# Neighbour stage in another order, with its transposes written as fp32 products with the identity

## The edit

Order: on VectorE `mask` of a tile moves from the end of its step to the next one, between the searches and the merge; on GpSimd the first half of the addition waits for the bars of the tile before (`barred`) instead of its mask, the second for the doubts of its own tile; on TensorE and ScalarE groups of transposes, the scores' second half, the spread of the inverse, the sum and their copies change places. The maximum is taken with its sign turned, so `negate_top` goes away and the exponential has a scale of -1. The copy of y goes from VectorE to ScalarE. The transposes, `nc.tensor.transpose`, become `nc.tensor.matmul` with the identity.

```diff
--- before.py
+++ after.py
@@ -662,7 +662,6 @@
         masked = enter(nc.sbuf_tensor("masked", [P, RING, N], FP32))
         scores = enter(nc.sbuf_tensor("scores", [P, 2, N], FP32))
         turned_sb = enter(nc.sbuf_tensor("turned_sb", [P, 2, TILES, P], FP32))
-        top = enter(nc.sbuf_tensor("top", [P, 1], FP32))
         minus_top = enter(nc.sbuf_tensor("minus_top", [P, RING], FP32))
         total = enter(nc.sbuf_tensor("total", [P, RING], FP32))
         found = enter(nc.sbuf_tensor("found", [P, 2, PARTS, H8], FP32))
@@ -707,11 +706,11 @@
         doubt_ready = enter(nc.semaphore("a_doubt"))
         doubts_made = enter(nc.semaphore("a_doubts_made"))
         doubts_in = enter(nc.semaphore("a_doubts_in"))
+        barred = enter(nc.semaphore("a_barred"))
         masked_ready = enter(nc.semaphore("a_masked"))
         inverse_ready = enter(nc.semaphore("a_inverse"))
         inverse_made = enter(nc.semaphore("a_inverse_made"))
         inverse_in = enter(nc.semaphore("a_inverse_in"))
-        top_ready = enter(nc.semaphore("a_top"))
         exp_ready = enter(nc.semaphore("a_exp"))
         turned = enter(nc.semaphore("a_turned"))
         turned_in = enter(nc.semaphore("a_turned_in"))
@@ -812,9 +811,11 @@
 
                 pool.wait_ge(rises_ready, t.count(1, 1))
                 if passed is not None:
-                    pool.wait_ge(masked_ready, passed.count(1, MASKED_FREE + 1))
+                    pool.wait_ge(barred, passed.count(1, 1))
                 width = POOL_COLS // 2
                 for k in range(2):
+                    if k == 1:
+                        pool.wait_ge(doubts_in, t.count(1, 1))
                     m = masked[:, t.ring, k * width:(k + 1) * width]
                     nc.gpsimd.tensor_tensor(m, m, shares[:, t.half, k * width:(k + 1) * width], ALU.add).then_inc(logits_ready, 1)
 
@@ -867,8 +868,8 @@
                 for u in range(min(GROUP, TILES - g * GROUP)):
                     j = g * GROUP + u
                     width = min(P, N - j * P)
-                    last = nc.tensor.transpose(ps[0:width, bank + u * P:bank + (u + 1) * P],
-                                               masked[:, t.ring, j * P:j * P + width], ident[:])
+                    last = nc.tensor.matmul(ps[0:width, bank + u * P:bank + (u + 1) * P],
+                                               masked[:, t.ring, j * P:j * P + width], ident[:], start=True, stop=True)
                 last.then_inc(turned, 1)
 
             def spread_inverse(t):
@@ -912,22 +913,23 @@
                     turn(older, 6)
                 if past:
                     turn(past, 0)
+                    turn(past, 1)
+                if tile(Y_LAG) and tile(Y_LAG).ends_group():
+                    convolve_1x1(tile(Y_LAG))
                 if here:
                     add_doubts(here)
                 if past:
-                    turn(past, 1)
+                    turn(past, 2)
+                if older:
+                    spread_inverse(older)
                 if coming:
                     score(coming, 1)
                 if past:
-                    turn(past, 2)
                     turn(past, 3)
-                if tile(Y_LAG) and tile(Y_LAG).ends_group():
-                    convolve_1x1(tile(Y_LAG))
+                if older:
+                    aggregate(older)
                 if past:
                     turn(past, 4)
-                if older:
-                    spread_inverse(older)
-                    aggregate(older)
 
             each_step(pe, body)
 
@@ -970,9 +972,15 @@
                 nc.scalar.activation(inverse_sb[:], ps[:, SUM_BANK + P:SUM_BANK + 2 * P], ACT.Copy).then_inc(inverse_in, 1)
 
             def exponentiate(t):
-                act.wait_ge(top_ready, t.count(1, 1))
-                nc.scalar.activation(masked[:, t.ring, :], masked[:, t.ring, :], ACT.Exp, bias=minus_top[:, t.ring:t.ring + 1],
+                act.wait_ge(masked_ready, t.count(1, MASKED_FREE + 1))
+                nc.scalar.activation(masked[:, t.ring, :], masked[:, t.ring, :], ACT.Exp, bias=minus_top[:, t.ring:t.ring + 1], scale=-1.0,
                                      accum_out=total[:, t.ring:t.ring + 1]).then_inc(exp_ready, 1)
+
+            def copy_y(t):
+                act.wait_ge(y_made, t.groups(FEAT_FREE + 1))
+                act.wait_ge(y_stored[t.group_par], t.same_group_par(16, 16))
+                width = t.group_at()[1]
+                nc.scalar.activation(y_sb[Y0:Y0 + C, t.group_par, 0:width], ps[Y0:Y0 + C, Y_BANK:Y_BANK + width], ACT.Copy).then_inc(y_in, 1)
 
             def copy_turned(t, g, used=None):
                 act.wait_ge(turned, t.count(T_GROUPS, g + 1))
@@ -987,23 +995,25 @@
                 coming, past, older = tile(-1), tile(3), tile(SUM_LAG)
                 if older:
                     copy_turned(older, 6)
+                if tile(COPY_LAG) and tile(COPY_LAG).ends_group():
+                    copy_y(tile(COPY_LAG))
                 if coming:
                     copy_scores(coming, 0, tile(1))
                 if past:
                     copy_turned(past, 0, tile(5))
-                    copy_turned(past, 1)
                 if coming:
                     if coming.c == 0:
                         begin_batch(coming)
                     rise(coming, tile(RING - 1))
                 if past:
-                    copy_turned(past, 2)
+                    copy_turned(past, 1)
+                if older:
+                    copy_inverse(older, tile(SUM_LAG + 1))
                 if coming:
                     copy_scores(coming, 1, None)
                 if past:
+                    copy_turned(past, 2)
                     copy_turned(past, 3)
-                if older:
-                    copy_inverse(older, tile(SUM_LAG + 1))
                 if tile(1):
                     exponentiate(tile(1))
                 if past:
@@ -1080,19 +1090,16 @@
 
                 low, high = scores[:, t.par, 0:POOL_COLS], scores[:, t.par, POOL_COLS:N]
                 step(nc.vector.tensor_scalar(low, low, bound[:, 0:1], 0.0, ALU.subtract, ALU.min))
-                return step(nc.vector.scalar_tensor_tensor(high, high, bound[:, 0:1], shares[:, t.half, POOL_COLS:N],
-                                                           ALU.subtract, ALU.min))
-
-            def mask(n, t):
+                nc.vector.scalar_tensor_tensor(high, high, bound[:, 0:1], shares[:, t.half, POOL_COLS:N],
+                                               ALU.subtract, ALU.min).then_inc(barred, 1)
+
+            def mask(t):
 
                 gate(dve, logits_ready, t.count(2, 2), dve_passed)
-                dve.wait_ge(chain, n)
+                gate(dve, barred, t.count(1, 1), dve_passed)
                 m = masked[:, t.ring, :]
-                nc.vector.tensor_tensor_reduce(m, m, scores[:, t.par, :], 1.0, NEVER, ALU.add, ALU.max, top[:, 0:1]).then_inc(masked_ready, 1)
-
-            def negate_top(t):
-                dve.wait_ge(masked_ready, t.count(1, MASKED_FREE + 1))
-                nc.vector.tensor_scalar(minus_top[:, t.ring:t.ring + 1], top[:], -1.0, None, ALU.mult).then_inc(top_ready, 1)
+                nc.vector.tensor_tensor_reduce(m, m, scores[:, t.par, :], -1.0, -NEVER, ALU.add, ALU.min,
+                                               minus_top[:, t.ring:t.ring + 1]).then_inc(masked_ready, 1)
 
             def invert_total(t):
                 dve.wait_ge(exp_ready, t.count(1, 1))
@@ -1107,12 +1114,6 @@
                 at = t.c % Y_TILES * P
                 nc.vector.tensor_tensor(agg[:, t.group_par, at:at + P], ps[:, SUM_BANK:SUM_BANK + P], inverse_sb[:],
                                         ALU.mult).then_inc(agg_ready, 1)
-
-            def copy_y(t):
-                dve.wait_ge(y_made, t.groups(FEAT_FREE + 1))
-                dve.wait_ge(y_stored[t.group_par], t.same_group_par(16, 16))
-                width = t.group_at()[1]
-                nc.vector.tensor_copy(y_sb[Y0:Y0 + C, t.group_par, 0:width], ps[Y0:Y0 + C, Y_BANK:Y_BANK + width]).then_inc(y_in, 1)
 
             def merge(t, n):
 
@@ -1135,13 +1136,13 @@
             def body(tile):
                 here, coming = tile(0), tile(-1)
                 if here:
-                    merge(here, search(here, 1))
+                    n = search(here, 1)
+                if tile(1):
+                    mask(tile(1))
+                if here:
+                    merge(here, n)
                 if tile(NORM_LAG):
                     normalise(tile(NORM_LAG))
-                if tile(1):
-                    negate_top(tile(1))
-                if tile(COPY_LAG) and tile(COPY_LAG).ends_group():
-                    copy_y(tile(COPY_LAG))
                 if tile(3):
                     invert_total(tile(3))
                 if here:
@@ -1150,7 +1151,7 @@
                     search(coming, 0)
                 if here:
                     settle_doubts(here)
-                    mask(bar(here), here)
```

(1 more changed line is left out.)

## The computation

```python
p = p / jnp.maximum(jnp.linalg.norm(p, axis=1, keepdims=True), 1e-12)
dist = _pairwise_distance(p)
_, nn_idx = jax.lax.top_k(-dist, K)              # K = 16
nbr = pts[bidx, nn_idx]
e = pts @ W_emb + b_emb
e_n = nbr @ W_emb + b_emb
cat = jnp.concatenate([jnp.broadcast_to(e[:, :, None, :], e_n.shape), e_n], axis=-1)
logits = jax.nn.leaky_relu(cat @ W_att + b_att, negative_slope=0.1)
attn = jax.nn.softmax(logits, axis=2)
agg = jnp.sum(nbr * attn, axis=2)
hfeat = jnp.concatenate([pts, agg], axis=-1)
y = hfeat @ W_conv + b_conv
```

## The kernel as it stood

| | |
|---|---|
| time, median of 3 (range) | 12935.22 us (12917.63 to 12935.37) |
| profiled execution: time, span | 12949.0 us, 12947.2 us |
| mean granted clock of TensorE | 0.838 |
| busy, share of the span | VectorE 86%, ScalarE 78%, TensorE 70%, GpSimd 23% |
| mask, L1091 | 3425 ns |
| one search, L1052; seven of them (timeline) | 376 ns; 2.15 us |
| copy of half the scores, L962 | 1472 ns |
| rise, L954; exponential, L974 | 2903 ns; 2935 ns |
| copy of four transposes, L983 | 555 ns |
| copy of the inverse, L970 | 296 ns |
| four transposes, L870 (timeline) | 0.63 us |

### One profiled run, no edit

How to read it: one execution, slowest core, us unless ns; L and a number is a source line. 1 busy time by engine, 2 the same in 40 slices (tenths; PEclk the granted TensorE clock), 3 DMA queues, 4 the chain that set the end, 5 groups by cost and what they waited for, 6 DMA issues and landing times. The chain is left out here.

```text
span 12947.2 us, 304970 instructions
## 1 busy us (share of the span) xinstructions
PE 9126.0 (70%) x105146; PEld 5952.5 (46%) x105146; DVE 11081.8 (86%) x24921; ACT 10096.9 (78%) x11352; POOL 2951.5 (23%) x1648
## 2 busy tenths in 40 slices
PE   2775577777777777777777777777777777767765
PEld 2664344444444444444444444444444444444443
DVE  1001599999999999999999999999999999999997
ACT  2332488888888888888888888888888888878876
POOL 0000022222222222222222222222222222222221
PEclk9887788888887888888888888888888788878877
DMA  9666700000000000000000000000000000000003
GB/s 145 166 169 177 229 3 15 16 15 16 15 16 15 16 15 16 15 4 16 15 16 15 15 15 15 15 15 15 15 15 3 15 15 16 15 15 15 15 3 122
DMA packets 267458, 479.24 MB, mean 37 GB/s; under 512 B 196964, under 2 KB 197348, under 8 KB 248356
## 3 DMA queue, kind: packets, MB, share of 16 engines
q1 hardware_dynamic: 261348, 407.82, 13.4%
q0 software_dynamic: 4608, 51.38, 1.1%
HBM read 353.59 MB, written 105.50 MB: 35 GB/s over the span
## 5 line engine op out<-in xcount | busy, mean ns | idle before, releaser
L819 POOL TENSOR_TENSOR masked<-masked,shares_a 128x784 f32<-128x784 f32 x1600 | 2930.9, 1854 | 8335.2 <-DVE top L1091 8305.1
L870 PE MATMUL psum<-ident_a,masked 128*128 128x128 f32 (+1 forms) x20000 | 3600.4, 317 | 872.7 <-ACT turned_sb L983 788.0
L983 ACT ACTIVATE turned_sb<-psum 128x512 f32<-128x512 f32 (+1 forms) x5600 | 3040.3, 555 | 1461.6 <-PE psum L870 1443.9
L870 PEld LDWEIGHTS psum<-ident_a,masked 128*128 128x128 f32 (+1 forms) x20000 | 2518.3, 160 | 2497.7 <-issue 2410.6
L1052 DVE MAX8 found<-scores 128x8 f32<-128x224 f32 x11200 | 3435.0, 376 | 115.6 <-ACT scores L962 83.1
L1091 DVE CUSTOM_DVE_ANT_0 masked<-masked,scores 128x3136 f32<-128x3136 f32 x800 | 2740.2, 3425 | 27.5
L889 PE MATMUL psum<-turned_sb,rows 128*32 128x128 f32 (+1 forms) x40000 | 2024.2, 342 | 769.3 <-ACT inverse_sb L970 769.3
L962 ACT ACTIVATE scores<-psum 128x1568 f32<-128x1568 f32 x1600 | 2354.6, 1472 | 176.3 <-DVE top L1091 144.9
L974 ACT ACTIVATE masked<-masked,minus_top 128x3136 f32<-128x3136 f32 x800 | 2348.0, 2935 | 0.0
L954 ACT ACTIVATE masked<-shares_a,own 128x3136 f32<-128x3136 f32 x800 | 2322.7, 2903 | 1.0
L889 PEld LDWEIGHTS psum<-turned_sb,rows 128*32 128x32 f32 (+1 forms) x40000 | 1555.1, 137 | 1136.9 <-issue 1136.9
(11 more groups left out here) (135 smaller groups left out, 5714.9 us busy)
## 6 DMA issues: line engine op xcount, KB each, us to landing
w_in<-in_L_conv_weight_dram SPq DMA_DIRECT2D x784, 144.0 KB, 2.8
points<-unit SPq DMA_DIRECT2D x128, 392.0 KB
shares_a<-share SPq DMA_DIRECT2D x32, 1568.0 KB
windows<-xg SPq DMA_DIRECT2D x42, 928.0 KB, 11.6
xg<-padded SPq DMA_DIRECT2D x32, 406.0 KB, 18.7
table<-table_sb SPq DMA_DIRECT2D x32, 404.2 KB
rows<-table SPq DMA_DIRECT2D x32, 396.0 KB
x_in<-in_x_dram POOLq DMA_DIRECT2D x8, 1568.0 KB, 13.1
```

Source lines behind the costliest of these rows:

```text
L819: nc.gpsimd.tensor_tensor(m, m, shares[:, t.half, k * width:(k + 1) * width], ALU.add).then_inc(logits_ready, 1)
L870: last = nc.tensor.transpose(ps[0:width, bank + u * P:bank + (u + 1) * P], masked[:, t.ring, j * P:j * P + width], ident[:])
L983: nc.scalar.activation(turned_sb[0:high, t.par, g * GROUP:g * GROUP + width // P, :].rearrange("p a b -> p (a b)"), ps[0:high, bank:bank + ...
```

## Measured

New time over old: 0.9595, so faster.

The kernel after takes 12406.28 us, median of 4 runs (12400.45 to 12415.89), beside 12932.31 us for the kernel before: a ratio of 0.9595, 95% interval 0.9581 to 0.961, 526 us less. Spread over 800 tiles that is 0.66 us a tile. The profiled execution took 12415.89 us with a span of 12414.2 us, and the granted clock of TensorE rose from 0.838 to 0.948 over the whole span.

The account below looks back on a forecast made before the run. VectorE was taken to bound the neighbour stage at 14.0 us a tile; 0.8 us off, limited by a nearly binding loop to 0.65, gives 13.35 us, 520 us less in 800 tiles: 12415 us. Predicted 12420 us, range 12180 to 13050.

Parts of the forecast that it names:

- VectorE's sum: VectorE, bounding the neighbour stage: sign change 0.14, copy of y 0.17, GpSimd's order 0.5; sum 0.8 us a tile, leaving 13.2.
- the first term: VectorE's small operation L1128 (0.73 us, its equal 0.22) sits behind GpSimd's addition; moving the halves beside searches takes 0.5 us off.
- the terms without a gain: VectorE's other two terms a tile: sign change of the maximum, 0.14 us, and copy of y to ScalarE, 0.17 us.
- The loop through ScalarE: Mask, copies, rise, inverse and seven searches: about 12.9 us a tile, 13.2 to 13.4 with hand-overs, binding nearly as hard.
- That 0.15 us a tile of VectorE's gain would be given back: Neighbour stage: of VectorE's 0.8 us a tile only 0.65 stays, 13.35 us forecast instead of 13.2, as the loop binds.
- TensorE pays 2.9 us a tile: TensorE: 25 products add 2.9 us a step, 13.2 us at the old clock; 11.5 at the full clock, inside the step.
- The way to the other side: TensorE's clock stays near 0.84; 13.2 us plus 1.5 of waits set a 14.7 us step, 13500 us; chance of slower 0.21.

## Afterwards

### Why the prediction was right, and where its parts were not

**The outcome.** 12420 us were forecast, 12406 measured. The main cause of the 4.05% is that VectorE, which sets the step, has a shorter one, and first of all that GpSimd's addition no longer runs beside the merge, VectorE's small operations that find a row's bound: 0.51 us a tile, or 408 of the 526 us. Three measurements show it. The operation ahead of the bound, 2 columns wide, fell from 731 to 221 ns. With only the second half of the addition held back, and the old order and the transposes kept, the kernel took 12662.51 us (ratio 0.9785). With everything new but GpSimd's two waits as they were, it took 14326 us, because two small operations of VectorE grew to 1101 and 1769 ns, each ending 0.03 to 0.04 us after the half of the addition that was running. The Trainium skill (SBUF — State Buffer, "Who interferes with whom") says that VectorE and GpSimd share one pair of ports, and that whoever comes second is blocked for the whole instruction of the other; those ends agree with it.

**VectorE's sum: 0.8 us a tile off.** The total was right, its make-up only in part. The forecast took off 0.5 us for the operation behind GpSimd, 0.14 us for the sign change and 0.17 us for the copy of y. All three left VectorE's busy time (407, 115 and 138 us over the whole run), but only the first shortened the mean step by its size.

- The sign change stood where VectorE waits for TensorE's answer on the doubts, the uncertain bounds. The stretch around it took 0.60 us with it and takes 0.61 us without, so it bought nothing in the usual step.
- The copy of y made about one step in four longer: 14.04 us where the usual one was 13.52. It went, but TensorE's 1x1 product now stands ahead of the answer on the doubts, and these steps are 13.63 us where the usual one is 12.74. They lie 0.89 us above it now and 0.52 us before.
- What the forecast did not have is a gain of the order itself. No large operation of VectorE stands directly behind the one whose result it reads any more, and lowered scores, mask and searches take 7.16 us instead of 7.42. This is read from the traces; no run moved the mask alone. The 5% point of the steps agrees: 13.00 us with the addition split in the old order, 12.74 us in the new order with transposes.

So the usual step went from 13.51 to 12.74 us, 0.77 us less, by 0.51 us of the first term and some 0.25 us of the order. That the gain without a term and the terms without a gain nearly cancel in the mean (0.66 us beside 0.65 forecast) is luck.

**The loop through ScalarE "binds nearly as hard", 13.2 to 13.4 us with hand-overs.** This step missed. In the usual step the masks lie 12.74 us apart, ScalarE sits idle for 0.75 us until the mask has ended, and VectorE waits for scores for only 11.2 us in 3000. The hand-overs were priced too high: the six operations of ScalarE in that loop add up to 7.26 us in the forecast (the whole loop to 12.84 us), yet from the start of its copy of scores after the mask to the end of its second copy ScalarE needs 6.8 us (7018.30 to 7025.08 in the trace), since each starts some 0.1 us before the recorded end of the one in front; with the searches and the mask that makes some 12.3 us. The forecast also set the loop, a sum for one usual step, beside 14.0 us, a mean that holds the long steps as well. The mean step of 13.40 us, close to the 13.35 forecast, has another make-up: 12.74 us, and above it the steps with a 1x1 product (13.63 us), the changes of batch and the 15 tiles whose best columns are searched again in full (25 to 27 us).

**That 0.15 us a tile of VectorE's gain would be given back.** Near in size (0.77 us off the usual step, 0.66 off the mean), wrong in cause: not the loop takes it but the steps with a 1x1 product, which lie further above the usual one than before, and in them the product for the doubts. VectorE waits for it 122.0 us in 3000 instead of 40.0, as TensorE has 2 us of 1x1 products ahead of it in about each fourth step and VectorE has no sign change or copy of y left to do meanwhile. Moving the 1x1 products behind the scores made the kernel slower, 12473.77 us, since the sum and the transposes of the next step came late instead.

**TensorE pays 2.9 us a tile and stays inside the step, as the clock rises.** The step that matters came: 11.5 us were estimated at the full clock, and it is busy 2627.35 / 225 = 11.7 us at 0.97. The 2.9 us at the old clock were not seen as such, since clock and work changed together. But the forecast left open how much of the result hangs on this. Little does: the new order with single transposes takes 12440.91 us, 495 us less than before, at a clock of 0.80, and the products in the old order took 12959.51 us, 0.2% more than before, at 0.961. The way to the other side (a clock near 0.84 and a step of 14.7 us) did not come.

**What each part is worth.** From 12936: splitting the addition -274 us; the new order, the sign and the copy of y on top -222 us; the products about -35 us, with intervals that overlap (transposes made twice, which hold the clock as high, gave -78 us, with intervals apart). The first alone could not give its 408 us, since in the old order VectorE then waited 51.6 us in 3000 for its scores; in the kernel after it is 11.2 us. How the 222 us divide between order, sign and copy was not tried by a run; by the trace of the usual step the sign change has no part in them.

### What to carry to other kernels

Compare equal small operations of one engine in the groups of lines: where one is three times as long as its twin, look in the timeline for what another engine runs just then, and whether both end together. Place GpSimd's long elementwise work beside VectorE operations that do not suffer from it (here MAX8, 376 ns beside the addition and 375 ns away from it in the kernel before), and count in advance where the wait will turn up once the engine in front is shortened. An operation that stands inside a wait costs busy time and no step time: taking it away buys nothing until the wait is shorter. Where an operation of an engine reads the result of the one just in front, another tile's work between the two can save time: some 0.25 us a step here. A higher granted clock of TensorE is worth only the waits for TensorE that it shortens; that it rose by 0.1 says nothing yet of the time.

### What was not expected of the hardware

- Transposes count for TensorE's clock. With each of a tile's 25 transposes made twice the granted clock was 0.954 over the span, with products 0.948, with single transposes 0.803. The Trainium skill (TensorE: Matmul & The Clock Gate, "Part 4: PE-mode transpose") says that transposes do not count as busy in the same way; here, with fp32 transposes, making each of them twice raised the clock as far as the products did, and the measurement decides.
- An operation of VectorE on 128 x 2 elements can take 1769 ns instead of 220, as it did with GpSimd's waits put back as they were: it ended 0.03 us after GpSimd's 128 x 784 addition, and the one before it, held by the first half, took 1101 ns. MAX8 beside the same additions kept its length: 375.6 ns, and 375.4 ns away from them, in the kernel before.
- Around the mask and the searches an operation of VectorE started 0.06 to 0.08 us before the recorded end of the one in front where it did not read its result, and 0.03 to 0.04 us after it where it did.
- A product of 128 x 128 with the identity is two instructions: 6.9 us for 25 of them in a tile, and two transposes each are 6.6 us.
